# Expert 0's weights staged in two buffers idle in the first stage, low halves split around the last routing, tiles 2 and 3 tested for loading earlier

**Profile.** The page is one execution under the profiler, slowest core; times in us unless marked ns, Lnnn a source line. Parts: engine busy times, 40 slices in busy tenths (PEclk is TensorE's granted clock), DMA queues, the critical chain, the costliest instruction groups (busy, mean ns, idle before and its releaser), DMA issues.

```text
span 579.2 us, 12128 instructions
## 1 busy us (share of the span) xinstructions
PE 503.4 (87%) x3418; PEld 469.5 (81%) x3419; DVE 345.3 (60%) x906; ACT 269.7 (47%) x575; POOL 306.9 (53%) x291
## 2 busy tenths in 40 slices
PE   1485855555999999999999999999999999999992
PEld 0474855445999999998999999999999999999992
DVE  4978688761665455647564756476537654665661
ACT  4787955141433444453455345534543454434530
POOL 3104677878923385469425833584459434924233
PEclk9999999985999999999999999999999999999997
DMA  4874543775452316423542254226412642232213
GB/s 127 260 255 129 167 168 112 220 208 169 148 130 40 49 30 183 77 37 121 100 72 37 91 127 73 36 84 135 69 26 74 160 53 40 49 49 29 27 18 38
DMA packets 41738, 58.19 MB, mean 100 GB/s; under 512 B 5504, under 2 KB 35328, under 8 KB 41568
## 3 DMA queue, kind: packets, MB, share of 16 engines
q0 software_dynamic: 18208, 35.27, 27.0%
q1 hardware_dynamic: 23168, 22.38, 13.6%
q10 hardware_dynamic: 320, 0.04, 0.0%
HBM read 32.40 MB, written 25.28 MB: 100 GB/s over the span
## 4 chain that ended last, share of the span: by engine, by line
PE 61%; POOL 7%; issue 7%; DVE 5%; ACT 4%; DMA 3%; ACTq 1%; POOLq 1%; DVEq 0%; SPq 0%
PE ps L1218 28%; PE ps L1255 20%; PE ps L1257 10%; POOL sent_rows L489 4%; PE ps L1200 2%; DMA out_dram<-y,dest 2%; POOL wts L528 2%; DVE hid_hi L1036 1%; ACT z L582 1%; PE ps L1133 1%; ACT wts L713 1%; ACT h_t L594 1%; DVE y_raw L1055 1%; DMA got<-sent_rows 1%; ACT hid L680 1%
## 5 line engine op out<-in xcount | busy, mean ns | idle before, releaser
L1218 PE MATMUL ps<-hin_hi,wts 128*128 128x256 f32 x1184 | 222.6, 286 | 3.4 <-DVE hin_lo L1015 3.4
L515 POOL DMA_INDIRECT out_dram<-y,dest x74 | 121.8, 1646 | 184.5 <-ACT y L702 129.5
L1255 PE MATMUL ps<-wts,hid_hi 128*128 x592 | 209.8, 395 | 0.9 <-DVE y_raw L1058 0.9
L1218 PEld LDWEIGHTS ps<-hin_hi,wts 128*128 128x128 f32 x1184 | 187.3, 192 | 4.2 <-issue 4.1
L1218 PE MATMUL ps<-hin_lo,wts 128*128 128x256 f32 x592 | 167.7, 283 | 0.0
L1257 PE MATMUL ps<-wts,hid_lo 128*128 x592 | 165.5, 280 | 0.0
L680 ACT ACTIVATE hid<-ps,b 128x256 f32<-128x256 f32 x296 | 113.2, 488 | 76.5 <-DVE dest L1030 68.4
L1255 PEld LDWEIGHTS ps<-wts,hid_hi 128*128 128x128 f32 x592 | 111.0, 188 | 26.7 <-issue 1.5
L1218 PEld LDWEIGHTS ps<-hin_lo,wts 128*128 128x128 f32 x592 | 113.7, 192 | 0.0
L1257 PEld LDWEIGHTS ps<-wts,hid_lo 128*128 128x128 f32 x592 | 111.2, 188 | 0.0
L702 ACT ACTIVATE y<-y_raw,gate 128x256 f32<-128x256 f32 x74 | 37.7, 510 | 151.9 <-DVE y_raw L1058 151.9
(11 more groups left out here) (172 smaller groups left out, 391.4 us busy)
## 6 DMA issues: line engine op xcount, KB each, us to landing
stage<-in_L_cond_exp_w_dram POOLq DMA_DIRECT2D x16, 1024.0 KB, 8.4
got<-sent_rows SPq DMA_DIRECT2D x37, 265.0 KB, 3.1
xin<-in_x_dram SPq DMA_DIRECT2D x8, 512.0 KB, 5.6
out_dram<-xr SPq DMA_DIRECT2D x8, 512.0 KB, 3.5
sent_rows<-pad_rows SPq DMA_DIRECT2D x9, 265.0 KB, 4.6
out_dram<-y,dest POOLq DMA_INDIRECT x74, 3.9
b_all<-in_L_cond_exp_b_dram SPq DMA_DIRECT2D x1, 1024.0 KB, 7.7
sent_rows<-rows,slot_u POOLq DMA_INDIRECT x64, 3.1
```

Source lines behind the costliest of these rows:

```text
L515: nc.gpsimd.indirect_dma_start(out=out, out_offset=bass.IndirectOffsetOnAxis(ap=dest[:, i, r:r + 1], axis=0), in_=y[:, i % 2, r, :], in_of ...
L1218: last = nc.tensor.matmul(hid_ps[:, k // 2, (k % 2) * ET:(k % 2 + 1) * ET], wts[:, off:off + P], part[:, i, tokens], start=(c == 0 and w = ...
L1255: nc.tensor.matmul(y_ps[r], hid_hi[:, i, tokens], w_sides[:, bass.ds(slot, 1), :, cols], start=(k == 0), stop=(k == FC - 1), skip_group_ch ...
```

**Old kernel.**

| | us |
|---|---|
| median of 3 runs (lowest to highest) | 582.56 (580.88 to 582.77) |
| profiled execution: time / span of the core | 580.8 / 579.2 |
| PE busy | 503.4 (87% of the span) |
| DVE busy | 345.3 (60%) |
| POOL busy | 306.9 (53%) |
| ACT busy | 269.7 (47%) |

**Task.**

```python
# step 1: x0..x3 are features 4g..4g+3
out = stack([x0*ct + x1*st, -x0*st + x1*ct, x2*cp + x3*sp, -x2*sp + x3*cp])
# step 2
h = (x - mu) * rsqrt(var + 1e-05) * ln_g + ln_b           # over the features of a token
h_norm = (h - m_t) * rsqrt(v_t + 1e-08)                   # over the tokens of a sequence
sty = (relu((subj_emb[ids] @ hyp_w1 + hyp_b1)) @ hyp_w2 + hyp_b2 -> relu(@ sty_w1 + sty_b1)) @ sty_w2 + sty_b2
gamma, beta = split(sty);  gamma = softplus(gamma) + 1e-08
h = h_norm * gamma[:, None, :] + beta[:, None, :]
probs = softmax(h @ router_w);  gates, idx = top_k(probs, 2);  gates /= gates.sum(-1)
hid  = relu(einsum('nd,edf->nef', h, exp_w1) + exp_b1)    # D = 256, FF = 1024, E = 8
eout = einsum('nef,efd->ned', hid, exp_w2) + exp_b2
return x + sum over the two experts of gate * eout
```

**Modification.** Expert 0's two weight matrices are loaded to `hid` and to a new early buffer `first_w2` instead of `stage`; expert 1's are loaded to `stage` at once, after the fourth pair is turned, and no longer between the scatters. ScalarE copies expert 0's high halves and the whole of expert 1's inside the loop over the pairs; expert 1's copy leaves the eviction of tile 0. VectorE's low half of expert 0 is split into two instructions: the part of the first layer between the last two routings (it was ahead of both), the part of the second layer after tile 0's rows, ahead of the tile table. TensorE does the last pair's logits before the ranking of the seventh pair. The tests for full tiles are made with 4, 4, 2 and 1 pairs left for tiles 0 to 3, instead of 4, 2 and 1 for tiles 0 to 2.

```diff
-EARLY = (4, 2, 1)
+EARLY = (4, 4, 2, 1)
...
+            first_w2 = sb_early("first_w2", [P, FC * D])
...
             pool.wait_ge(rotated, 2)
-            load_expert(0)
+            pool.dma_start(hid[:].rearrange("p (c f) -> p c f", c=DC),
+                           exp_w1[0].rearrange("(c p) f -> p c f", p=P)).then_inc(first_w_in, 16)
+            pool.dma_start(first_w2[:].rearrange("p (c d) -> p c d", c=FC),
+                           exp_w2[0].rearrange("(c p) d -> p c d", p=P)).then_inc(first_w_in, 16)
+            pool.wait_ge(rotated, 4)
+            load_expert(1)
...
                 for n in pairs:
-                    if n == PAIRS - 3:
-                        pool.wait_ge(w_ready, 1)
-                        load_expert(1)
                     pool.wait_ge(rows_filled, n + 1)
...
-            def high_half(e, h):
-
-                act.wait_ge(stage_in, 32 * (e + 1))
-                cols = slice(h * (WE // 2), (h + 1) * (WE // 2))
-                return nc.scalar.copy(wts[:, 2 * e * WE + cols.start:2 * e * WE + cols.stop], stage[:, cols])
+            def high_first(part, src):
+
+                act.wait_ge(first_w_in, 32)
+                return nc.scalar.copy(wts[:, part], src)
+
+            def high_second():
+
+                act.wait_ge(stage_in, 32)
+                nc.scalar.copy(wts[:, 2 * WE:3 * WE], stage[:]).then_inc(w_high, 1)
...
                 apply_norm(n - 1)
-                fill_rows(n - 2)
                 if routed_at(n):
                     gate_exp(routed_at(n) - 1)
-                    if routed_at(n) == 1:
-                        high_half(0, 0)
-                    if routed_at(n) == 2:
-                        high_half(0, 1).then_inc(w_high, 1)
+                fill_rows(n - 2)
+                if routed_at(n) == 1:
+                    high_first(slice(0, DC * FF), hid[:])
+                if routed_at(n) == 2:
+                    high_first(slice(DC * FF, WE), first_w2[:]).then_inc(w_high, 1)
+                if routed_at(n) == 3:
+                    high_second()
...
-                            if isinstance(t, int) and t == 0:
-                                high_half(1, 0)
-                                high_half(1, 1).then_inc(w_high, 1)
...
-            def low_halves(e):
-
-                for h in range(2):
-                    cols = slice(h * (WE // 2), (h + 1) * (WE // 2))
-                    hi = slice(2 * e * WE + cols.start, 2 * e * WE + cols.stop)
-                    lo = slice(hi.start + WE, hi.stop + WE)
-                    last = nc.vector.tensor_tensor(wts[:, lo], stage[:, cols], wts[:, hi], ALU.subtract)
-                last.then_inc(w_ready, 1)
+            def low_first(part, src):
+
+                lo = slice(part.start + WE, part.stop + WE)
+                return nc.vector.tensor_tensor(wts[:, lo], src, wts[:, part], ALU.subtract)
...
             time_coefs(PAIRS - 1)
-            dve.wait_ge(w_high, 1)
-            low_halves(0)
             route(len(GROUPS) - 2)
             early_full(1)
+            dve.wait_ge(w_high, 1)
+            low_first(slice(0, DC * FF), hid[:]).then_inc(first_low, 1)
             route(len(GROUPS) - 1)
...
             step(0, 0, True)
+            low_first(slice(DC * FF, WE), first_w2[:]).then_inc(w_ready, 1)
...
+            logits_and_back(PAIRS - 1)
             rank(len(GROUPS) - 2)
-            logits_and_back(PAIRS - 1)
             rank(len(GROUPS) - 1)
```

More of the change, by code:

```diff
@@ L250, in moe_kernel @@
         table_ready = sem("table_ready")
+        first_w_in = sem("first_w_in")
+        first_low = sem("first_low")
         stage_in = sem("stage_in")
@@ L711, in step @@
                             slot = act.value_load(table[0:1, T_SLOT, bass.ds(t, 1)], min_val=0, max_val=1)
-                            act.wait_ge(stage_in, (e + 3) * 32)
+                            act.wait_ge(stage_in, (e + 2) * 32)
                             nc.scalar.copy(wts[:, bass.ds(slot * (2 * WE), WE)], stage[:]).then_inc(w_high, 1)
@@ L1206, in first, with first_layer @@
                         t, i = s - 1, (u - 1) % 2
-                        def first_layer(side, need):
-                            pe.wait_ge(w_ready, need)
+                        def first_layer(side, ready, need):
+                            pe.wait_ge(ready, need)
                             pe.wait_ge(hin_low, t + 1)
@@ L1225, in first @@
                         if isinstance(t, int) and t == 0:
-                            first_layer(0, 1)
+                            first_layer(0, first_low, 1)
                             pe.wait_ge(table_ready, 1)
@@ L1233, in first @@
                                 with pe.If(slot < 1):
-                                    first_layer(0, need)
+                                    first_layer(0, w_ready, need)
                                 with pe.Else():
-                                    first_layer(1, need)
+                                    first_layer(1, w_ready, need)
                 if first_before_next(s):
```

**Outcome.** New time over old: 0.9846, so faster.

The changed kernel takes 573.42 us (median of 4 runs) against 582.65 us for the kernel before; the ratio is 0.9846, with a 95% interval of 0.9824 to 0.9868. The forecast was 575.9 us with a range of 572.5 to 579.0. The profiled execution took 571.4 us with a span of 569.7 us.

What follows compares the result with a forecast made beforehand. TensorE's unbroken work, from the second tile's first layer, was taken to bound the kernel: 127.9 us plus 2.2 low half and about 1.3 ranking gives 131.4 instead of 138.07, 6.7 us less, so 575.9 us, range 572.5 to 579.0.

Steps and rivals of the forecast that it cites:

- TensorE's unbroken work: TensorE is 99% busy from about 145 us; its unbroken work begins with the second tile's first layer, at 138.07 us before.
- the third tile's load: SyncE's load, 3.31 us to 135.4, after the seventh pair's scatter; loaded after the sixth pair, in by about 122.
- VectorE's chain: Decides the second tile's first layer after the change: table (120.2 us before), eviction and split of tile 0, low rows.
- ScalarE's 3.75 us copy: Copy of expert 1, ahead of the rounding after tile 0's eviction; the change takes it out of VectorE's chain.
- 2.2 us of low half: Half of VectorE's 4.48 us low split, claimed to stand ahead of the tile table after the change.
- 131.4 us: Predicted start of the second tile's first layer, instead of 138.07: 6.7 us less.
- 127.9 us: Start allowed without the copy: tile 0's split to 127.1, then 0.7 us for the second tile's low rows.
- 1.3 for the ranking of the seventh pair: About 1.3 us added to the first layer's start because the seventh pair is ranked later.
- The opposite case: A tile not full at its earlier test: first layer at 147, some 9 us later, about 592 us; chance 7%.
- the 144.5: In the opposite case, when tile 1 would be in, about 144.5 us, after waiting for all scatters and the table.

**Why the prediction was right.**

**What bounds the kernel.** The forecast said that the time is set by when TensorE's unbroken work begins, the second tile's first layer, and that everything after it is kept. It is so. Span less that start is 579.2 - 138.07 = 441.1 us before, 569.7 - 129.00 = 440.7 after, 571.2 - 129.60 = 441.6 with the earlier tests alone and 575.5 - 134.66 = 440.8 with all of the change but the tests. It holds only while no later load is waited for: with the fourth tile loaded after all scatters it is 577.8 - 128.66 = 449.1 us.

**The main cause.** TensorE had waited 10.9 us for the third tile's load, which SyncE could issue only after the seventh pair's scatters had landed; its transposes stand ahead of the second tile's first layer in TensorE's program. With the full tiles tested for earlier, that load goes out by 118.8 us instead of 132.1 and this wait is gone. What holds the first layer now is VectorE's chain, as the forecast had it: TensorE waits 7.0 us for the second tile's low rows, behind the tile table, the eviction of tile 0 and its split. The kernel before with nothing but the four new numbers for the tests took 572.9 us, a ratio of 0.984 (0.9811 to 0.9869), and its first layer started at 129.60 us instead of 138.07. That is the whole gain, as far as it can be measured.

**The weights' part.** All of the change but the tests gained 4.8 us by itself (577.14 us, ratio 0.9918), because the seventh pair's scatters went out sooner: no weight load of 2 us stood between the scatters any more, and those of the fifth and sixth pairs began at 92.07 us instead of 93.84. It shortened the way to the same load; on top of the earlier tests it moves the start by 0.6 us (129.60 to 129.00) and the time by nothing that can be measured (572.9 us with the tests alone against 571.41, 572.42 and 574.43 for the changed kernel). The forecast had taken ScalarE's 3.75 us copy off the path and put 2.2 us of low half onto it. Both came about, with 2.28 us of low half ahead of the table, and where the copy was the chain now runs over VectorE's split of tile 0, so that little is won.

**The term that was mis-sized.** The forecast gave the start as 131.4 us and it was 129.00. To 127.9 us it had added 2.2 for the low half and 1.3 for the ranking of the seventh pair, which now comes after the last pair's logits. Instead tile 0's low rows started at 112.04 us, 1.8 sooner than the 113.86 of before. What was overlooked is a small reordering in the diff: ScalarE does the gates' exponential ahead of the 1.0 us copy of the rows, which VectorE's routing used to wait behind. Each of three routings ended about 0.7 us sooner, so the third handed over its slots at 91.30 us instead of 93.39. With that order alone put back the third routing ended at 93.47 and the first layer started at 131.07 us, near the forecast's 131.4. That nearness is partly luck: tile 0's low rows then started at 114.10 us, so the ranking cost 0.24 us and not 1.3, while from the table's end to the first layer it took 8.2 us (122.91 to 131.07) where the forecast's sum has 7.7 (120.2 to 127.9). And 131.07 is 1.5 us later than with the earlier tests alone, so without this reordering the rest of the change lengthened the path. The times, 573.40 to 573.68 us with the order put back against 571.41, 572.42 and 574.43, do not show those 2 us; the claim rests on the traces.

**What the sum left out.** The forecast spoke of the third tile's load and not of the fourth's. Before, the fourth tile was asked for at 146.2 us and needed at 151.6, and TensorE did not wait for it; with TensorE 9 us ahead it is needed at 142.1, when the load after all scatters has not even been issued (it went out at 143.6 us where it was left until then). Without its early test one run took 579.5 us: TensorE waited 4.4 us, and the next first layer took 8.15 us instead of 5.70 at a granted clock of 0.52. So most of the gain hangs on a condition that the forecast did not name, namely that expert 0's list held the whole fourth tile, 1024 rows, after seven pairs. It did: the load went out at 130.8 us, while the last pair's scatters still ran.

**The opposite case.** The forecast's risk, that a tile is not yet full at its earlier test, did not come about: three loads went out by 118.8 us. What it would have cost for the second tile was not tried; the fourth tile, when it was left until after all scatters, was in at 146.4 us, 1.9 later than the 144.5 that the forecast gave for such a load.

**What to carry to other kernels.**

When a wait is taken away, look at what the engine meets next, one and two steps on, at the new times: a transfer that was early enough before can become the next wait. Two parts of a change that shorten the same wait from both ends don't add up; run each alone before crediting either. In a chain of small steps between engines, look at the order of short operations on a helper engine too: here it moved the start of the second tile's first layer by 2.07 us, more than the 0.6 us that the whole weights' part, with this order in it, gave on top of the earlier tests.

**What the runs showed of the hardware.**

Two waits of TensorE cost more than their length here. After the 7.0 us wait ahead of the second tile's first layer the granted clock is 0.50 from 127 to 131 us in the changed kernel, the lower of the two levels, 1.2 GHz, and this first layer takes 7.66 us instead of the 5.70 us that it takes at 1.00. The 4.4 us wait for the fourth tile was followed by a clock of 0.52 from 146 to 151 us and cost 2.45 us more on the next first layer.

The Trainium skill, "TensorE: Matmul & The Clock Gate", Part 1 on the clock gate, says that the default state is throttled and that activity releases the throttle. The trace agrees: after the 4.4 us wait the granted clock is 0.52 from 146 to 151 us, 0.80 from 151 to 156 and 1.00 from 156 to 170, with TensorE at work all along from 148 us, and the first layer after the wait takes 8.15 us against 5.70 in unbroken work.

Scatters are not all alike: most of the row scatters take 0.97 us on GpSimd, but single ones take 1.56 to 3.17 us in the changed kernel. The two longest, 3.17 us from 104.79 and 2.42 us from 113.35, fall together with VectorE's two low halves (from 104.83 and 112.65 us, some 2.3 us each); in the kernel before, two scatters of 1.96 and 1.90 us (from 98.94 and 101.20) fall together with its undivided low half of 97.78 to 102.26. That they do is read from the traces; that one causes the other was not tested.
